# Gathered rows behind sorted experts: a landing place for every batch, norm factors on VectorE, batch 0's keys and values first

**Profiler page.** The page is one execution under the profiler, slowest core; times in us unless marked ns, Lnnn a source line. Parts: engine busy times, 40 slices in busy tenths (PEclk is TensorE's granted clock), DMA queues, the critical chain, the costliest instruction groups (busy, mean ns, idle before and its releaser), DMA issues. The chain is left out here.

```text
span 1924.6 us, 34339 instructions
## 1 busy us (share of the span) xinstructions
PE 1521.5 (79%) x12506; PEld 1194.7 (62%) x12506; DVE 957.4 (50%) x1949; ACT 689.2 (36%) x1527; POOL 528.3 (27%) x954
## 2 busy tenths in 40 slices
PE   4898694865688742999248998998779999999876
PEld 3565473754456542888235666665468888888765
DVE  2676451447645541111235676676335655556652
ACT  1464442321454510111115666665433333332121
POOL 2210026015543403000454345541023233322110
PEclk8798877887898955999668999997889999999986
DMA  5322192445644226885366545543030000000001
GB/s 133 81 68 47 42 355 87 132 130 163 142 110 115 56 82 241 305 313 217 97 142 150 129 108 119 121 105 73 2 107 7 7 7 1 7 7 2 1 7 45
DMA packets 89773, 195.52 MB, mean 102 GB/s; under 512 B 14000, under 2 KB 62512, under 8 KB 81040
## 3 DMA queue, kind: packets, MB, share of 16 engines
q1 hardware_dynamic: 76688, 172.97, 31.8%
q0 software_dynamic: 4608, 12.59, 2.2%
q10 hardware_dynamic: 8320, 7.87, 1.2%
HBM read 136.37 MB, written 57.02 MB: 100 GB/s over the span
## 5 line engine op out<-in xcount | busy, mean ns | idle before, releaser
L951 DVE TENSOR_REDUCE a_sb_mx<-a_mx 128x4 f32<-128x1024 f32 x192 | 234.8, 1223 | 127.6 <-PE a_mx L785 114.3
L706 ACT ACTIVATE a_sb_probs<-a_ex 128x512 f32<-128x512 f32 x384 | 208.8, 598 | 163.9 <-PE a_ex L806 163.5
L1313 DVE RECIPROCAL a_sb_rden<-a_ot 128x256 f32<-128x256 f32 x64 | 112.0, 1750 | 99.4 <-PE a_ot L1197 99.4
L806 PE MATMUL a_ex<-a_sb_QP,a_sb_KP 49*128 49x256 f32 x768 | 101.8, 343 | 38.8 <-ACT a_sb_probs L706 27.3
L249 POOL DMA_INDIRECT a_sb_landing<-f_y_slots,g_pos x48 | 46.6, 970 | 297.0 <-POOLq L143 272.3
L305 PE MATMUL a_gp<-g_ident,a_sb_xn 128*128 128x128 f32 x160 | 31.2, 327 | 121.4 <-POOL a_sb_xn L209 78.0
L806 PEld LDWEIGHTS a_ex<-a_sb_QP,a_sb_KP 49*128 49x128 f32 x768 | 62.7, 196 | 95.0 <-issue 59.0
L819 PE MATMUL a_ot<-a_sb_probs,a_sb_v 128*32 128x256 f32 x1536 | 111.7, 412 | 2.1 <-ACT a_sb_probs L706 2.1
L785 PE MATMUL a_mx<-a_sb_KP,a_sb_QP 48*128 48x256 f32 x768 | 90.5, 314 | 13.6 <-DVE a_sb_mx L951 12.6
L305 PEld LDWEIGHTS a_gp<-g_ident,a_sb_xn 128*128 128x128 f32 x160 | 20.8, 164 | 127.7 <-issue 58.6
L1099 POOL TENSOR_TENSOR a_sb_q_lo<-a_sb_whole,a_sb_q_hi 128x512 fp32r<-128x512 f32 x32 | 40.5, 1267 | 172.6 <-ACT a_sb_q_hi L1128 172.6
(11 more groups left out here) (416 smaller groups left out, 3658.2 us busy)
## 6 DMA issues: line engine op xcount, KB each, us to landing
f_sb_wb<-f_w SPq DMA_DIRECT2D x20, 2052.0 KB, 11.4
a_q_moved<-a_sb_qs SPq DMA_DIRECT2D x24, 512.0 KB, 5.9
a_sb_QP<-a_q_moved SPq DMA_DIRECT2D x48, 256.0 KB, 4.4
a_sb_kvT<-ctxT SPq DMA_DIRECT2D x32, 256.0 KB, 2.9
a_k_moved<-a_sb_ks SPq DMA_DIRECT2D x16, 512.0 KB, 3.5
a_sb_KP<-a_k_moved SPq DMA_DIRECT2D x32, 256.0 KB, 5.8
a_sb_QP<-a_q_moved SPq DMA_DIRECT2D x48, 128.0 KB, 4.8
f_x_slots<-f_sb_zero SPq DMA_DIRECT2D x1, 6144.0 KB, 20.4
```

Of the source, the lines that this page charges most:

```text
L706: act.activation(probs[:, group % 3, 2 * (u % 2) + par], EX[par][:], ACT.Exp, scale=scale)\
L806: op = pe.matmul(EX[par][:, t, :], KP[at:at + R + 1, b % KB, u % KM, t * P:(t + 1) * P], QP[at:at + R + 1, b % 3, u, :], start=True, stop= ...
L951: dve.tensor_reduce(pair, MX[:], AX.X, ALU.max, negate=True).then_inc(mx_read, 1)
L1313: dve.reciprocal(rden[:, n], OT[n][:, 1, :])
```

**Timings so far.**

| what | value |
|---|---|
| time, median of 3 runs | 1914.66 us (1912.45 to 1920.79) |
| profiled execution: its time, its span | 1926.37 us, 1924.6 us |
| TensorE matmul busy, share of the span | 1521.5 us, 79% |
| VectorE busy | 957.4 us, 50% |
| ScalarE busy | 689.2 us, 36% |
| GpSimd busy | 528.3 us, 27% |
| granted TensorE clock, mean | 0.875 of full speed |
| retention: first load issued | 425.40 us from the span's start |
| double attention: first load issued | 925.10 us from the span's start |

**Reference program.**

```python
h = _layernorm(x)                       # mean and variance over the 256 features
x = x + attention_or_retention(h, ctx)  # queries from h; keys and values from ctx
h = _layernorm(x)
x = x + experts(h)                      # top 2 of 16 (first), top 1 of 8 (second)
...                                     # and so on, eight parts in all
```

**Change tried.** Landing places: one for each of the 8 batches, with a semaphore each, so the gathers no longer wait for a place to be taken, and are issued earlier (four batches at the start). In the attention the norm factors and the normalisation of the first layer move from GpSimd to VectorE; in both parts the factors are computed for batches 0 and 1, 2 and 3, and 4 to 7 together, with fused operations. From step 0 on, the additions of arrived rows stand behind their step's other work. Batch 0's `k` and `v` are done before its rows are transposed, and in the attention the fill of the key tile and the preparation of the routing constants come behind the first norm.

```diff
+def arrived_norm_factors(dve, g, first, last, ln):
+    at = slice(first * TT, (last + 1) * TT)
+    ln = ln[:, :, 0:at.stop - at.start]
...
+    dve.scalar_tensor_tensor(out=ln[:, 1, :], in0=ln[:, 1, :], scalar=0.25, in1=ln[:, 1, :], op0=ALU.mult, op1=ALU.mult)
...
+    inverse_root(dve, g.rstd[:, at], ln[:, 3, :], ln[:, 4, :])
...
-        self.rows = sb("landing", [P, 2, self.n, TT, D])
-        self.landed, self.taken, self.arrived = landed, sem("taken"), sem("arrived")
+        self.rows = sb("landing", [P, B, self.n, TT, D])
+        self.landed = landed

     def gather(self, pool, g, b):
-        at_least(pool, self.taken, b - 1)
...
-ARRIVALS = {-1: ([0, 1], [0]), 0: ([2, 3], [1]), 1: ([4, 5], [2, 3]), 2: ([6, 7], [4, 5]), 3: ([], [6, 7])}
...
+GATHERS = {-1: [0, 1, 2, 3], 0: [4, 5], 1: [6, 7]}
+ADDS = {-1: [0, 1], 0: [2, 3], 1: [4, 5], 2: [6, 7]}
+NORMS = [[0, 1], [2, 3], [4, 5, 6, 7]]
+
+def with_arrivals(s, step):
+    adds = [("arrive", b) for b in ADDS.get(s, [])] + [("factors", b) for b in ADDS.get(s, []) if b in (n[-1] for n in NORMS)]
+    gathers = [("gather", b) for b in GATHERS.get(s, [])]
+    return gathers + adds + step if s < 0 else gathers + step + adds
+
+def context_first(steps):
+    early = [("k", 0), ("v", 0)]
+    return [steps[0] + early] + [[u for u in step if u not in early] for step in steps[1:]]
...
-        steps = [arrivals(i - 1) + step for i, step in enumerate(steps)]
+        steps = context_first([with_arrivals(i - 1, step) for i, step in enumerate(steps)])
...
-            sp.wait_ge(fixed, 2)
+            if not arriving:
+                sp.wait_ge(fixed, 2)
             for what, b in moves:
+                if what == "q_in" and b == 0 and arriving:
+                    sp.wait_ge(fixed, 2)
...
-                    elif what == "factors":
-                        pool.wait_ge(rows_in_flight.arrived, b + 1)
-                        batch_norm_factors(pool, g, first_of(b), b, ln)
-                    elif what == "norm":
+                    elif what == "norm" and not (arriving and b < B):
...
-            dve.memset(KP[:].bitcast(F32), 1.0).then_inc(fixed, 1)
-            if L[-1].router:
+            def prepare():
+                dve.memset(KP[:].bitcast(F32), 1.0).then_inc(fixed, 1)
+                if L[-1].router:
...
+                    elif what == "factors":
+                        arrived_norm_factors(dve, g, first_of(b), b, arrived_ln)
+                    elif what == "norm" and arriving and b < B:
+                        if b >= 1:
+                            full(dve, "xT", b - 1)
+                        normalise(dve, g, b, xn, xn_ready)
+                        if b == 0:
+                            prepare()
...
-                        batch_norm_factors(dve, g, first_of(b), b, ln)
+                        arrived_norm_factors(dve, g, first_of(b), b, arrived_ln)
```

More of the change, by code:

```diff
@@ L135, in __init__ @@
         self.y_slots = [None, None]
-        self.landed = [[ctx.enter_context(nc.semaphore(f"g_landed{layer}_{i}")) for i in range(2)] for layer in range(2)]
+        self.landed = [[ctx.enter_context(nc.semaphore(f"g_landed{layer}_{i}")) for i in range(B)] for layer in range(2)]
         self.moved = [ctx.enter_context(nc.semaphore(f"g_scattered{layer}")) for layer in range(2)]
@@ L234, in batch_norm_factors @@
         root(eng, g.rstd[:, at], ln[:, 3, :], g.rstd[:, at], ln[:, 4, :])
+def arrived_norm_factors(dve, g, first, last, ln):
+    at = slice(first * TT, (last + 1) * TT)
+    ln = ln[:, :, 0:at.stop - at.start]
+    st = lambda i: g.stats[:, at, i]
+    dve.tensor_tensor(ln[:, 0, :], st(1), st(4), ALU.add)
+    dve.tensor_tensor(ln[:, 1, :], st(1), st(4), ALU.subtract)
+    dve.tensor_tensor(ln[:, 2, :], st(2), st(5), ALU.add)
+    dve.drain()
+    dve.tensor_scalar(g.mean[:, at], ln[:, 0, :], 0.5, None, ALU.mult)
+    dve.scalar_tensor_tensor(out=ln[:, 1, :], in0=ln[:, 1, :], scalar=0.25, in1=ln[:, 1, :], op0=ALU.mult, op1=ALU.mult)
+    dve.tensor_scalar(ln[:, 2, :], ln[:, 2, :], 1.0 / D, EPS, ALU.mult, ALU.add)
+    dve.drain()
+    dve.tensor_tensor(ln[:, 3, :], ln[:, 1, :], ln[:, 2, :], ALU.add)
+    dve.drain()
+    inverse_root(dve, g.rstd[:, at], ln[:, 3, :], ln[:, 4, :])
 class Arrival:
@@ L241, in __init__ @@
         self.layer, self.n = layer, 2 - layer
-        self.rows = sb("landing", [P, 2, self.n, TT, D])
-        self.landed, self.taken, self.arrived = landed, sem("taken"), sem("arrived")
+        self.rows = sb("landing", [P, B, self.n, TT, D])
+        self.landed = landed
     def gather(self, pool, g, b):
-        at_least(pool, self.taken, b - 1)
         for t in range(TT):
             for i in range(self.n):
-                pool.indirect_dma_start(self.rows[:, b % 2, i, t, :], None, g.y_slots[self.layer],
+                pool.indirect_dma_start(self.rows[:, b, i, t, :], None, g.y_slots[self.layer],
                                         bass.IndirectOffsetOnAxis(g.pos[self.layer][:, i, b * TT + t:b * TT + t + 1], 0))\
-                    .then_inc(self.landed[b % 2], 16)
+                    .then_inc(self.landed[b], 16)
     def add(self, dve, g, b):
-        dve.wait_ge(self.landed[b % 2], 16 * TT * self.n * (b // 2 + 1))
+        dve.wait_ge(self.landed[b], 16 * TT * self.n)
         xb = g.x[:, b * TT:(b + 1) * TT, :]
         if self.layer == 1:
-            dve.tensor_tensor(xb, xb, self.rows[:, b % 2, 0], ALU.add).then_inc(self.taken, 1)
+            dve.tensor_tensor(xb, xb, self.rows[:, b, 0], ALU.add)
             dve.drain()
@@ L261, in add @@
                 for t in range(TT):
[L262 to L266, removed]
+                    dve.scalar_tensor_tensor(out=xb[:, t], in0=self.rows[:, b, i, t, :],
+                                             scalar=g.weight[:, i, b * TT + t:b * TT + t + 1], in1=xb[:, t],
+                                             op0=ALU.mult, op1=ALU.add)
                 dve.drain()
-        next_stats(dve, g, b).then_inc(self.arrived, 1)
+        next_stats(dve, g, b)
         dve.drain()
-ARRIVALS = {-1: ([0, 1], [0]), 0: ([2, 3], [1]), 1: ([4, 5], [2, 3]), 2: ([6, 7], [4, 5]), 3: ([], [6, 7])}
-def arrivals(s):
-    gathers, adds = ARRIVALS.get(s, ([], []))
-    return [("gather", b) for b in gathers] + [("arrive", b) for b in adds] + [("factors", b) for b in adds[-1:]]
+GATHERS = {-1: [0, 1, 2, 3], 0: [4, 5], 1: [6, 7]}
[8 more added lines that the diff above has]
+    return [steps[0] + early] + [[u for u in step if u not in early] for step in steps[1:]]
 def first_of(b):
-    return next(adds[0] for _, adds in ARRIVALS.values() if b in adds)
+    return next(together[0] for together in NORMS if b in together)
 def add_to_x(dve, g, b, y):
@@ L429, in attention16 @@
         if arriving:
-            rows_in_flight = Arrival(sb, sem, g.landed[1], 1)
-        if len(L) > 1 or arriving:
-            ln = sb("ln", [P, 6, 2 * TT])
+            rows_in_flight, arrived_ln = Arrival(sb, sem, g.landed[1], 1), sb("arrived_ln", [P, 6, 4 * TT])
+        if len(L) > 1:
+            ln = sb("ln", [P, 6, TT])
         if L[-1].router:
@@ L604, in _ @@
                         rows_in_flight.gather(pool, g, b)
-                        if b == 1:
+                        if b == 3:
                             fill_ones()
-                    elif what == "factors":
-                        pool.wait_ge(rows_in_flight.arrived, b + 1)
-                        batch_norm_factors(pool, g, first_of(b), b, ln)
-                    elif what == "norm":
+                    elif what == "norm" and not (arriving and b < B):
                         if b >= B:
@@ L849, in _ @@
                 dve.sem_inc(factors, 1)
-            dve.memset(KP[:].bitcast(F32), 1.0).then_inc(fixed, 1)
-            if L[-1].router:
[L852 to L858, removed]
+            def prepare():
+                dve.memset(KP[:].bitcast(F32), 1.0).then_inc(fixed, 1)
+                if L[-1].router:
+                    dve.wait_ge(first_in, first_all)
+                    dve.wait_ge(softplus, 1)
+                    dve.tensor_scalar(sp_t[:, 3, :], sp_t[:, 0, :], 0.0, None, ALU.max)
+                    dve.drain()
+                    dve.tensor_tensor(spq[:], sp_t[:, 3, :], sp_t[:, 2, :], ALU.add)
+                    dve.drain()
+                    dve.tensor_tensor(qe[:], qe[:], spq[:, H:H + KD], ALU.mult).then_inc(centre, 1)
             def bias_q(b):
@@ L1369, in retention16 @@
     span = range(-1, B + 5)
-    steps = [(arrivals(s) if arriving else []) + [(what, s - part) for what, part in RETENTION_ORDER if 0 <= s - part < B]
-             for s in span]
+    steps = [[(what, s - part) for what, part in RETENTION_ORDER if 0 <= s - part < B] for s in span]
+    if arriving:
+        steps = context_first([with_arrivals(s, step) for s, step in zip(span, steps)])
     moves = [(what, s - part) for s in span for what, part in RETENTION_MOVES if 0 <= s - part < B]
@@ L1404, in retention16 @@
         if arriving:
```

(2 more changed lines are left out.)

**Forecast.** The prediction took GpSimd's norm factors to hold up the filling of the attention, which is bound elsewhere once full. 1914.7 - 24.6 (attention) + 3 (retention) gave about 1893 us, between 1881 and 1908.

**Effect.** New time over old: 0.9886, so faster.

The changed kernel takes 1894.87 us (median of 4, 1887.94 to 1900.78) against 1916.24 us for the kernel before beside it: ratio 0.9886, 95% interval 0.9845 to 0.9927, or 14 to 30 us. Its profiled execution took 1900.78 us, with a span of 1899.0 us.

| part | before, us | after, us | touched |
|---|---|---|---|
| first attention | 215.4 | 211.4 | no |
| first experts | 194.1 | 191.5 | no |
| retention | 254.4 | 250.9 | yes |
| second experts | 245.3 | 244.0 | no |
| double attention | 471.6 | 457.4 | yes |

What follows compares the result with a forecast made beforehand.

Steps and rivals of the forecast that it cites:

- GpSimd's factor chain held the attention's start: Double attention, filling: GpSimd's norm factors, with a drain between tiny operations, hold everything up; scores begin 38.0 us after first maxima.
- moving the factors to VectorE, and dropping the landing waits, is what frees it: Attention's filling: factors on VectorE for two or four batches at once, without landing waits, were to win 24.6 us.
- 7 us off the start of the maxima: Attention's start: batch 0's queries wait for GpSimd's subtraction behind batch 1's factors; the maxima were to start 7 us earlier.
- counter-case: Retention's start slips 15 us, attention's first step stays bound by row transfers, only 4 us won: 1926 us; slower 0.06.
- 13.6 us of waiting for rows: Attention, before the scores: TensorE's 13.64 us idle for batch 2's normalised rows from GpSimd was to go whole.
- 4 of the 7.1 us of waiting for the maxima: Attention: of TensorE's 7.14 us idle for batch 0's maxima, 4 were to go; the maxima's round trip stays.
- the sum: Attention's forecast gain: 7 us, the whole 13.6 and 4 of the 7.1, 24.6 us together.
- 3 us charged to the retention: Retention's start: norm waits for batch 1's arrival and early values stand ahead of the transposes; net loss of 3 us.

**Why the prediction was right, and where its steps were not.**

The kernel went from 1916.24 to 1894.87 us; 1893 was forecast, faster by over 0.5% with a chance of 0.81. The main cause of the measured outcome: while the attention fills (from its first load to the transposes of its ninth batch), the norm factors no longer stand in GpSimd's queue ahead of the subtractions and rows that TensorE needs next. With that order alone (additions and factors behind their step's other work, the factors in three groups instead of five, the key tile filled later), GpSimd still computing the factors and keys and values in their old place, the ninth batch reached TensorE after 181.4 us instead of 196.2 (183.8 with the whole change), and the kernel took 1902.57 us, ratio 0.9939 (0.9917 to 0.996). The subtractions of batches 0 to 2, which had begun 6.61, 11.3 and 10.3 us behind their inputs, then began 0.08, 5.5 and 0.08 us behind them. How much of this is the place and how much the smaller number of groups was not tried. The Trainium skill, "TensorE: Matmul & The Clock Gate", section "Architectural detail: the array is 16× 32×32, not 1× 128×128", says that GpSimd is strictly first in, first out in each of its Q7 cores. The trace before agrees: a subtraction whose inputs were ready at 953.74 began at 960.35, right behind the factors.

- *That GpSimd's factor chain held the attention's start* was right. It was read from the subtraction that came 6.61 us late and from TensorE's wait of 13.64 us for rows. After the change the subtraction came 0.08 us behind its input and that wait was gone.
- *That moving the factors to VectorE, and dropping the landing waits, is what frees it* was only half right. VectorE's factors alone on the kernel before brought the ninth batch to 187.1 us, so they suffice; but with GpSimd's factors put back into the changed kernel it was 184.8 and the total 1894.61 us, so they are not needed. The landing places alone gave 193.1. The step that failed was to read the engine as the cause where the place in its queue was.
- *7 us off the start of the maxima* was mis-sized: they started 49.4 us after the first load instead of 52.2, 2.8 us earlier. TensorE first waited 6.87 us for VectorE, which clears the key tile (5.18 us, from 932.06) ahead of emptying batch 0's values, and then 11.41 us for the key rows to come back from DRAM. The prediction had named that second wait only as its counter-case.
- *13.6 us of waiting for rows and 4 of the 7.1 us of waiting for the maxima*, 17.6 together between the first maxima and the first scores, measured 19.0 (38.0 to 19.0 us). Up to the scores the sum was 24.6 forecast, 21.8 measured.
- *What was left out* is VectorE's price for the work it takes over, which the sum put at nothing: 6.5 us of that are given back in the next step, 27.4 us instead of 20.9, because the additions of batches 6 and 7 and the factors of 4 to 7 now hold VectorE for 7.0 us ahead of its maxima. With these additions and factors a step earlier that step took 20.8 us and the ninth batch came after 179.8. Another 1.8 us go in the four steps behind it, 85.3 us instead of 83.5, where VectorE's normalisation stands ahead of the maxima: the steps of batches 5 and 6 took 21.5 us in all four kernels with that normalisation on VectorE and 21.0 in all five with it on GpSimd. And 1.2 us go between the first scores and the fourth batch's transposes. The attention's filling thus gained 12.4 us, not 24.6.
- *3 us charged to the retention* had the wrong sign. The loss at its start is real: the first rows reached TensorE 9.8 us later, and the early keys and values by themselves cost 3.0 us at the last batch (190.4 against 187.4). But before, gathers that had waited 2.34 us for a place and then took 10.15 us to issue stood ahead of the first score masks on GpSimd, which cost TensorE a wait of 8.51 us. The prediction took the landing waits for a matter of the attention. With the landing places and the earlier gathers alone the retention took 249.6 us instead of 254.4, and with two places and the old steps put back into the changed kernel 255.2 and the total 1910.86 us, ratio 0.9961.

So that the total came out near the forecast is in part luck: of 12.2 us too much in the attention (24.6 against 12.4), 7.7 were made up for in the retention, where a loss of 3 was a gain of 4.7. These two fillings sum to 17.1 us where 21.6 were forecast; the measured difference of the medians is 21.4, and its interval, 14 to 30 us, holds 17.1. The rest was not traced to the change: unchanged parts differ by as much between profiles.

Whether VectorE's factors add anything once the order is right: no total shows that they do. With landing places for all batches the ratio was 0.9886 with them and 0.9886 without (filling 183.8 and 184.8); with two places 0.9961 (0.9935 to 0.9987) with them and 0.9894 (0.986 to 0.9929) without (184.6 and 180.3). There they cost time by these ratios, more than the fillings explain; why stays open. With the factors back on GpSimd and all places kept, the fourth batch's transposes came 7.5 us later, but the five steps behind them took 6.5 us less.

**What to carry to other kernels.**

When an engine is late while a pipeline fills, look first at what stands ahead in its queue: moving the work of later batches behind the operations that the next engine waits for won 14.8 us of the filling here, moving it to another engine in the old order 9.1 us, and the totals (ratios 0.9939 and 0.9932) don't differ. Work that is moved to an engine with idle time must be put where that engine is idle in the same step; here 6.5 of 21.8 us were given back one step later. Where an engine that issues transfers must wait for buffers, the wait and the late issuing also hold that engine's other work: the masks, not the gathered rows, were what came late.

**What the runs showed of the hardware that was not expected.**

The first pause in GpSimd's factor chain was longer when gathers had been issued just before it: 1.65, 6.47 and 6.04 us in three steps of the kernel before, and 0.50 us with the order alone, where GpSimd's norm and subtractions lie between (POOL's timeline of the kernel before, then of the one with the order alone and late keys). In the three steps the last packets of the gathers ended at 952.94, 977.62 and 1002.03 us and the pauses 0.67, 0.85 and 0.90 us later. That the pause waits for the gathers to finish fits these rows but was not tried.

```profile
978.47 0.24 POOL L224 TENSOR_SCALAR g_ln_mean<-a_sb_ln 128x4 f32<-128x4 f32 x1 [6.47 <-issue]
```

```profile
955.93 0.24 POOL L224 TENSOR_SCALAR g_ln_mean<-a_sb_arrived_ln 128x4 f32<-128x4 f32 x1 [0.50 <-issue]
```

The same normalisation of 128x256 takes 1225 ns on GpSimd and 408 ns on VectorE (medians over the kernel before).
